# A DLRM tower on one core: the last tile's pair copies and first layer taken by halves of its samples, and five smaller moves

## The diff under test

The first-layer products of the last tile run in two groups of 64 samples (`h` = 0: quarters 0 and 2; `h` = 1: quarters 1 and 3), the first as soon as its quarters are out; the copies are ordered by quarter, and part of quarter 0 (and 2) is copied in full at the half of the last `gram`. Ten matmuls on the identity between the last tile's dense products are gone. `relu2(2)` stands ahead of `turned_out(16)`. `turn(8)` stands ahead of `layer1(0, 0)`. VectorE makes 3 instead of 4 one-hot chunks in units 0 and 8, 4 instead of 3 in unit 9, ScalarE the rest. Unit 0 runs the first three chunks of both tables ahead of the fourth. The separate copies that repeat the first turned group (`repeat`) are gone: `turned_out` copies it twice from PSUM. ScalarE copies the dense rows one unit earlier.

```diff
-DVE_CHUNKS = [4, 3, 4, 3, 4, 3, 4, 3, 4, 3]
+DVE_CHUNKS = [3, 3, 4, 3, 4, 3, 4, 3, 3, 4]
-WARM_UPS = [2, 3, 10]
+WARM_UPS = [2, 3]
             def look_up(u):
                 if u == 0:
-                    for part in range(PARTS):
+                    for chunks in (range(DVE_CHUNKS[0]), range(DVE_CHUNKS[0], HALF_CHUNKS)):
                         for b in range(SIDE):
-                            unit_part(u, b, part)
+                            unit_part(u, b, 0, chunks)
+                    for b in range(SIDE):
+                        unit_part(u, b, 1)
...
-                if t <= 1:
-                    pe.wait_ge(again_set, t + 1)
...
+            def last_layer1_pairs(t, c, h):
+                into = last_hid1_ps[c].rearrange("p (a h n) -> p a h n", h=BESIDE, n=LANE)[:, :, h, :]
+                for s in range(SLOTS):
+                    half = pairs[t % 2][:, s, :].rearrange("p (a h n) -> p a h n", h=BESIDE, n=LANE)[:, :, h, :]
+                    last = nc.tensor.matmul(into, w1_sb[:, s, c * P:(c + 1) * P], half, start=False,
+                                            stop=(h == BESIDE - 1 and s == SLOTS - 1))
+                if h == BESIDE - 1:
+                    last.then_inc(hid1_done, 1)
...
+            turn(8)
             layer1(0, 0)
-            turn(8)
             layer1(0, 1)
...
             pe.wait_ge(y_out, 3)
-            keep_warm(WARM_UPS[2])
             layer1_dense(3, CHUNKS1 - 1, last_hid1_ps[CHUNKS1 - 1])
-            pe.wait_ge(pairs_out_v, 4)
-            pe.wait_ge(pairs_out_s, 8)
-            for c in range(CHUNKS1):
-                layer1_pairs(3, c, last_hid1_ps[c])
+            for h in range(BESIDE):
+                pe.wait_ge(pairs_out_v, 4 + h)
+                pe.wait_ge(pairs_out_s, 7 + h)
+                for c in range(CHUNKS1):
+                    last_layer1_pairs(3, c, h)
             last_layers(3)
...
             def turned_out(k):
                 dve.wait_ge(turn_done, k + 1)
-                bring_out_turned(nc.vector.tensor_copy, k).then_inc(turn_out_v, 1)
+                last = bring_out_turned(nc.vector.tensor_copy, k)
+                if TURNS[k][1] == 0:
+                    last = bring_out_turned(nc.vector.tensor_copy, k, AGAIN)
+                last.then_inc(turn_out_v, 1)
...
             def last_pairs_out(t):
                 dve.wait_ge(gram_half_done, 1)
                 dve.wait_ge(hid1_done, CHUNKS1 * (t - 1))
-                for q in (0, 1):
-                    bring_out_under(nc.vector.tensor_copy, t, q, 0, LANE // 2)
+                bring_out_under(nc.vector.tensor_copy, t, 0, 0, LANE // 2).then_inc(under_out_v, 1)
+                dve.wait_ge(under_out_v, 2 * t + 1)
+                bring_out_over(nc.vector.tensor_copy, t, 0, 0, LANE // 2)
                 dve.wait_ge(gram_done, t + 1)
-                for q in (0, 1):
-                    bring_out_under(nc.vector.tensor_copy, t, q, LANE // 2).then_inc(under_out_v, 1)
-                for q in (0, 1):
-                    dve.wait_ge(under_out_v, 2 * t + q + 1)
-                    last = bring_out_over(nc.vector.tensor_copy, t, q)
-                last.then_inc(pairs_out_v, 1)
+                bring_out_under(nc.vector.tensor_copy, t, 0, LANE // 2).then_inc(under_out_v, 1)
+                dve.wait_ge(under_out_v, 2 * t + 2)
+                bring_out_over(nc.vector.tensor_copy, t, 0, LANE // 2).then_inc(pairs_out_v, 1)
+                bring_out_under(nc.vector.tensor_copy, t, 1).then_inc(under_out_v, 1)
+                dve.wait_ge(under_out_v, 2 * t + 3)
+                bring_out_over(nc.vector.tensor_copy, t, 1).then_inc(pairs_out_v, 1)
-            repeat(0)
...
-            first_turned_out(12)
+            turned_out(12)
             turned_out(14)
+            relu2(2)
             turned_out(16)
-            relu2(2)
             last_pairs_out(3)
...
-                if u == UNITS - 3:
+                if u == UNITS - 4:
                     act.wait_ge(dense_in, 16)
```

More of the change, by code:

```diff
@@ L147, in dlrm_tower @@
         ident_set = sem("ident_set")
-        again_set = sem("again_set")
         one_set = sem("one_set")
@@ L251, in lookup_bank, with unit_part @@
                 return lookup_ps[n % 2][:, 0:samples(n) // STEP, :]
-            def unit_part(u, b, part):
+            def unit_part(u, b, part, chunks=range(HALF_CHUNKS)):
                 m, h = u // 2, u % 2
@@ L260, in unit_part @@
                     pe.wait_ge(low_set, SIDE * u + b + 1)
-                for c in range(HALF_CHUNKS):
+                for c in chunks:
                     if part == 0 and b == 0 and c < DVE_CHUNKS[u]:
@@ L484, in bring_out_under, with bring_out_over @@
             return last
-        def bring_out_over(copy, t, q):
+        def bring_out_over(copy, t, q, n0=0, n1=LANE):
             for g in range(QUAD):
-                last = bring_out_columns(copy, t, q, g, OVER_LANES[g], OVER[g])
+                last = bring_out_columns(copy, t, q, g, OVER_LANES[g], OVER[g], n0, n1)
             return last
@@ L532, in _ @@
                         turned_out(k)
[L534 to L537, removed]
             def rest_onehot(u):
@@ L561, in pairs_out @@
                 last.then_inc(pairs_out_v, 1)
[L563 to L566, removed]
             def last_pairs_out(t):
@@ L570, in last_pairs_out @@
                 dve.wait_ge(hid1_done, CHUNKS1 * (t - 1))
-                for q in (0, 1):
-                    bring_out_under(nc.vector.tensor_copy, t, q, 0, LANE // 2)
+                bring_out_under(nc.vector.tensor_copy, t, 0, 0, LANE // 2).then_inc(under_out_v, 1)
+                dve.wait_ge(under_out_v, 2 * t + 1)
+                bring_out_over(nc.vector.tensor_copy, t, 0, 0, LANE // 2)
                 dve.wait_ge(gram_done, t + 1)
-                for q in (0, 1):
-                    bring_out_under(nc.vector.tensor_copy, t, q, LANE // 2).then_inc(under_out_v, 1)
-                for q in (0, 1):
-                    dve.wait_ge(under_out_v, 2 * t + q + 1)
-                    last = bring_out_over(nc.vector.tensor_copy, t, q)
-                last.then_inc(pairs_out_v, 1)
-            repeat(0)
+                bring_out_under(nc.vector.tensor_copy, t, 0, LANE // 2).then_inc(under_out_v, 1)
[4 more added lines that the diff above has]
+                bring_out_over(nc.vector.tensor_copy, t, 1).then_inc(pairs_out_v, 1)
             rest_onehot(UNITS - 2)
             rest_onehot(UNITS - 1)
-            repeat(1)
             turned_out(6)
             pairs_out(0)
-            first_turned_out(8)
+            turned_out(8)
             pairs_out(1)
@@ L699, in last_pairs_out @@
                 act.wait_ge(hid1_done, CHUNKS1 * (t - 1))
-                for q in (2, 3):
-                    bring_out_under(nc.scalar.copy, t, q, 0, LANE // 2)
+                bring_out_under(nc.scalar.copy, t, 2, 0, LANE // 2).then_inc(under_out_s, 1)
+                act.wait_ge(under_out_s, 2 * t + 1)
+                bring_out_over(nc.scalar.copy, t, 2, 0, LANE // 2)
                 act.wait_ge(gram_done, t + 1)
[L703 to L707, removed]
+                bring_out_under(nc.scalar.copy, t, 2, LANE // 2).then_inc(under_out_s, 1)
+                act.wait_ge(under_out_s, 2 * t + 2)
+                bring_out_over(nc.scalar.copy, t, 2, LANE // 2).then_inc(pairs_out_s, 1)
+                bring_out_under(nc.scalar.copy, t, 3).then_inc(under_out_s, 1)
+                act.wait_ge(under_out_s, 2 * t + 3)
+                bring_out_over(nc.scalar.copy, t, 3).then_inc(pairs_out_s, 1)
             pairs_of(0, 2)
```

## The computation

```python
e = jnp.stack([tbl_f[ids[:, f]] for f in range(26)], axis=1)      # 512 x 26 x 128
combined = jnp.concatenate([dense[:, None, :], e], axis=1)        # 27 features
inter = jnp.einsum('bfd,bgd->bfg', combined, combined)
iu, ju = jnp.triu_indices(27, k=1)                                # 351 pairs
h = jnp.concatenate([inter[:, iu, ju], dense], axis=1)            # 512 x 479
h = jnp.maximum(h @ W_top1 + b_top1, 0.0)                         # 512
h = jnp.maximum(h @ W_top2 + b_top2, 0.0)                         # 256
y = h @ W_top3                                                    # 1
```

## Where the time went without the edit

| what | value |
|---|---|
| median of 3 runs | 108.66 us (108.45 to 108.93) |
| the profiled execution's own time; its span | 108.98 us; 107.1 us |
| TensorE busy | 98.6 us (92%) |
| VectorE / ScalarE / GpSimd busy | 67.9 / 60.0 / 64.5 us |
| `gram` products (L324), 128x64 weights, 54 columns, x512 | 16.2 us busy |
| chain that ended last, by engine | PE 66%, DVE 14%, ACT 14%, issue 3% |
| granted TensorE clock, all stretches read | 1.00 |

### One profiled run, no edit

How to read it: one execution, slowest core, us unless ns; L and a number is a source line. 1 busy time by engine, 2 the same in 40 slices (tenths; PEclk the granted TensorE clock), 3 DMA queues, 4 the chain that set the end, 5 groups by cost and what they waited for, 6 DMA issues and landing times.

```text
span 107.1 us, 2624 instructions
## 1 busy us (share of the span) xinstructions
PE 98.6 (92%) x1040; PEld 86.9 (81%) x1040; DVE 67.9 (63%) x160; ACT 60.0 (56%) x149; POOL 64.5 (60%) x71
## 2 busy tenths in 40 slices
PE   3999999999999899699989999899998996996992
PEld 3647888888888689589989999699996994995990
DVE  3499999999899688990974069500796023498000
ACT  5438639749839958610993068640785312487232
POOL 2777877777877777887777777777777700000000
DMA  2889999998997136922211221211222100000000
GB/s 52 286 249 350 368 371 344 323 356 226 330 317 246 54 71 198 244 78 57 58 49 49 72 57 49 55 49 49 55 64 57 51 24 0 6 6 0 0 0 1
DMA packets 7249, 14.12 MB, mean 132 GB/s; under 512 B 2115, under 2 KB 2115, under 8 KB 7238
## 3 DMA queue, kind: packets, MB, share of 16 engines
q1 hardware_dynamic: 5046, 9.71, 27.0%
q0 software_dynamic: 2048, 4.20, 14.6%
q10 hardware_dynamic: 144, 0.05, 0.2%
HBM read 13.96 MB, written 0.00 MB: 130 GB/s over the span
## 4 chain that ended last, share of the span: by engine, by line
PE 66%; DVE 14%; ACT 14%; issue 3%; POOL 1%; DVEq 0%; POOLq 0%; ACTq 0%
PE gram_ps L266 28%; PE gram_ps L324 15%; DVE pairs L479 12%; PE hid_ps L338 9%; ACT pairs L479 4%; PE turn_ps L304 3%; ACT parts L620 2%; PE turn_ps L338 2%; PE hid_ps L333 2%; ACT onehot L637 2%; DVE hid L549 2%; PE hid_ps L370 2%; PE hid_ps L360 2%; ACT distance L634 2%; PE gram_ps L378 1%
## 5 line engine op out<-in xcount | busy, mean ns | idle before, releaser
L242 POOL DMA_INDIRECT rows<-tbl,index x64 | 63.8, 996 | 20.5 <-issue 19.2
L266 PE MATMUL gram_ps<-onehot,parts 128*128 128x512 f32 (+1 forms) x160 | 37.8, 391 | 1.5 <-ACT onehot L637 1.3
L266 PEld LDWEIGHTS gram_ps<-onehot,parts 128*128 128x128 f32 x160 | 28.7, 196 | 8.3 <-ACT onehot L637 1.9
L479 DVE COPY pairs<-gram_ps 12x128 f32<-12x128 f32 (+2 forms) x72 | 19.3, 268 | 17.4 <-PE gram_ps L324 16.3
L479 ACT COPY pairs<-gram_ps 12x128 f32<-12x128 f32 (+2 forms) x72 | 17.7, 246 | 14.6 <-PE gram_ps L324 13.6
L524 DVE TENSOR_SCALAR onehot<-ids_sb,row_id 128x1024 fp32r<-128x1024 int32 (+2 forms) x35 | 23.6, 712 | 2.0 <-PE gram_ps L266 1.5
L324 PEld LDWEIGHTS gram_ps<-feat 128*64 128x64 f32 x512 | 15.7, 138 | 0.9 <-issue 0.6
L324 PE MATMUL gram_ps<-feat 128*64 128x54 f32 x512 | 16.2, 222 | 0.2 <-issue 0.2
L338 PE MATMUL hid_ps<-pairs,w_sb 128*128 128x128 f32 x112 | 14.7, 276 | 0.3 <-ACT pairs L479 0.3
L528 DVE TENSOR_TENSOR parts<-table_sb,parts 128x512 fp32r<-128x512 f32 x20 | 13.5, 679 | 0.7 <-ACT parts L620 0.7
L338 PEld LDWEIGHTS hid_ps<-pairs,w_sb 128*128 128x128 f32 x112 | 13.5, 192 | 0.5 <-DVE pairs L479 0.5
(11 more groups left out here) (43 smaller groups left out, 58.0 us busy)
## 6 DMA issues: line engine op xcount, KB each, us to landing
table_sb<-padded SPq DMA_DIRECT2D x20, 256.0 KB, 6.0
ids_sb<-ids_rows SPq DMA_DIRECT2D x4, 512.0 KB, 6.9
w_sb<-w SPq DMA_DIRECT2D x5, 256.0 KB, 4.0
rows<-tbl,index POOLq DMA_INDIRECT x64, 3.5
w_sb<-w SPq DMA_DIRECT2D x1, 512.0 KB, 4.4
dense_rows<-dense_t SPq DMA_DIRECT2D x1, 256.0 KB, 6.8
dense_sb<-dense_pair_columns SPq DMA_DIRECT2D x1, 256.0 KB
index<-ids ACTq DMA_DIRECT2D x1, 52.0 KB, 1.8
```

Source lines behind the costliest of these rows:

```text
L242: pool.indirect_dma_start(rows[:, t, n, :], None, tables[f], bass.IndirectOffsetOnAxis(ap=index[:, t, f:f + 1], axis=0),).then_inc(gathere ...
L266: last = nc.tensor.matmul(lookup_bank(n), parts[u % 2][:, part, b, c * DIM:(c + 1) * DIM], onehot[u % 2][:, c, b, 0:samples(n)].rearrange( ...
L479: return copy(to.rearrange("p (i j) n -> p i j n", j=2), source.rearrange("p n i j -> p i j n"))
```

## Forecast, written ahead of the run

TensorE was taken to bound the kernel nearly everywhere. From 108.66 us, 1.9 us before the last gram and 1.8 us at the end gave 105.0, taken as 105.2 us for new waits; 80% range 104.3 to 106.8 us.

## Measured

The edit saved 1.0% of the run time.

| | before | after |
|---|---|---|
| median | 109.45 us, 12 runs (108.45 to 109.94) | 108.75 us, 12 runs (107.59 to 115.56) |
| ratio | 1 | 0.990 (95% interval 0.986 to 0.994) |
| profiled execution; its span | 108.98 us; 107.1 us | 107.59 us; 105.8 us |
| TensorE busy | 98.6 us (92%) | 99.9 us (94%) |
| VectorE / ScalarE / GpSimd busy | 67.9 / 60.0 / 64.5 us | 67.5 / 61.8 / 64.1 us |

Four of the 12 executions after the change took 114 to 116 us at a granted clock of 0.94; the ratios and the experiments' times leave such executions out, and the median of the other eight is 108.2 us. By the ratio the change is worth about 1.1 us (0.6 to 1.5), where 3.5 us were forecast. Both 108.2 and 108.75 us lie above the forecast range, which ends at 106.8 us. The profiled execution after the change, 107.59 us, is the fastest of its 12, so its rows show the change at its best.

A forecast was written before the change was run, and what follows sets the result against it.

The forecast's parts named there:

- 64 columns should cost about 0.06 us: Last tile's layer one: an instruction with 64 moving columns takes about 0.06 us against 0.11 for 128, 1.9 us a half.
- term of 1.8 us for the end: After the last gram: layer one's first half hides behind the copies, only the second stays; 1.8 us less.
- A rival named: Last tile's layer one: 64 columns cost as much as 128, the end loses 0.9 us, time 107.7 us; no chance given.
- The other rival: Last layers: without ten warming matmuls TensorE runs at half rate, costing about 3 us, ending near 109.8 us; no chance given.
- the two stalls: Lookup units 7 and 9: TensorE's waits of 0.36 and 0.90 us for ScalarE one-hots give 0.9 us.
- unit 0: First lookup unit: a gain of 0.2 us.
- `turn(8)` moved into a gap: Ahead of layer one of tile 0: turn(8) fills a 0.5 us TensorE gap, gaining 0.4 us.
- the pair copies keep their time: Last tile: copies end 4.3 us after gram as before; quarters 0 and 2 are out 2.4 us before that.
- the gathers cap the lead: Before the last turns: the last gather lands unmoved at 87.3 us, so about 1.3 of 1.5 us gained passes.
- the relu taken ahead of a copy: After layer two of the third tile: relu2(2), put ahead of the copy, starts 0.6 us sooner.

## Afterwards

### Why the prediction was wrong

The main cause of the measured outcome: the change wins about 1.7 to 2.5 us ahead of the last tile's `gram` and gives 1.2 us back behind it, because splitting the last tile's first layer into two groups of 64 samples nearly doubled its time on TensorE, from 3.84 to 7.35 us. I had forecast a gain at both places, 1.9 and 1.8 us. That the kernel would get faster was right; the amount, 1.1 us by the ratio of 0.990 instead of 3.5, was not.

- **Failed: "64 columns should cost about 0.06 us".** The whole term of 1.8 us for the end, one half of the layer hidden behind the copies and the other half costing 1.9 us, hung on it. I put series of 16 float32 matmuls behind the last layer of the changed kernel, with weights and moving operands of several widths. There one instruction of 64 moving columns with 128 columns of weights costs 0.11 us, what one of 128 columns costs to within 0.01 us; 96 and 32 columns cost the same, and only 256 cost more (0.22 us). Below 128 moving columns the weights set the pace: with 64 columns of weights the same 64 moving columns took 0.056 us. The layer's pair products so took 7.35 us instead of 3.84; 2.4 us of it ran under the copies, 5.0 us stayed behind them. With the end change alone the kernel took 1.4% longer (111.0 against 109.3 us); with all but the end change it took 1.9% less (107.2 us). These two add up to a gain of about 0.4 us, the whole change won 1.1; each of the two is known to about 0.7 us only, so the difference is within the noise.
- **Where the estimate came from.** I took 0.032 us from the products of `gram`, whose weights are 64 columns wide, and doubled it for weights of 128. But successive products of `gram` go to alternating halves of the array's columns, and such a pair overlaps: in the series put behind the kernel, 64 columns of weights against 64 moving columns took 0.033 us in alternating halves and 0.056 us in one. The right starting point was 0.056, which gives 0.11 for 128 columns of weights. The Trainium skill, "TensorE: Matmul & The Clock Gate", section "LDWEIGHTS (loading the stationary operand)", puts a load at its columns divided by 1.2, in nanoseconds: an estimate of 107 ns for 128 columns and 53 ns for 64. The measured 111 and 56 ns per instruction agree. On the alternating halves, the Trainium skill, "TensorEngine Tiling (Array Packing)", section "Key Properties", says that different tiles can load weights and multiply in parallel; 33 against 56 ns agrees with that.
- **A rival named, but mispriced.** The prediction said that if 64 columns cost as much as 128, the end would lose 0.9 us and the time be 107.7 us. The mechanism is the one that was found. Its price does not follow from the prediction's own figures: two halves of 3.8 us, less 2.4 us hidden, leave 5.2 us where 3.8 stood, a loss of 1.4 us and a time of 108.2 us. The end lost 1.2 us. The rival's 107.7 us, a gain of 1.0 us over the 108.66 us on which the prediction stood, comes close to the measured gain of 1.1 us (from 109.45 us, the median before over all 12 executions) partly by luck, since the loss was put 0.3 us too low. The forecast range ended at 106.8 us and had no place for this rival.
- **The other rival fell.** It said that TensorE runs the last layers at half rate without the ten warming matmuls. With four of them put back, so that TensorE was busy until the first half, the halves took 3.74 and 3.57 us, against 3.78 and 3.57 without, and the time was the same within the noise (ratio 0.9885 against 0.990). In the changed kernel the 128-column products of layer two, right behind, ran 16 in 2.00 us, against 1.95 before.
- **Held for the two stalls, missed for unit 0: the lookups.** I forecast 0.9 us from two stalls of 0.36 and 0.90 us, in which TensorE waited for one-hots of ScalarE, and 0.2 us from the new order in the first lookup unit. Both stalls vanished, and the first `gram` began 1.4 us sooner, 0.5 us more than the stalls' term. The new order gave nothing: the first 48 lookup matmuls took 13.65 us instead of 13.62.
- **Held: `turn(8)` moved into a gap, 0.4 us.** By the second `gram` the lead over the kernel before had grown from 1.42 to 1.87 us. It stayed there up to layer two of the third tile.
- **Held: the pair copies keep their time.** The 24 copies of VectorE for the last tile took 6.17 us instead of 6.15, and quarter 0 was out 2.4 us ahead of the rest.
- **Held, but it varies: the gathers cap the lead.** I forecast that the last gather would not move and leave 1.3 us of the lead, and that the relu taken ahead of a copy would add 0.6. In the profile of the changed kernel, its fastest execution of twelve, the last gather was issued 0.45 us earlier than in the one before, TensorE hardly waited, and the last `gram` began 2.55 us sooner, 0.7 us of it by the relu. With the end put back the gather was issued at 85.18 us instead of 84.39, TensorE waited 1.01 us, and `gram` began 1.7 us sooner. Two more kernels with the same moves, one with four warming matmuls and one with the matmul series behind it, were like the second: a wait of 0.9 us, and 1.8 us. The forecast 1.9 us lies between.

### What to carry to other kernels

Before splitting a matmul's moving columns to start sooner, ask what paces it: here, with float32 weights of 128 columns, 32 to 128 moving columns cost the same (0.11 us), so halves double the work, and a split pays only if more than half of the doubled work hides; of 7.35 us only 2.4 did. A split in which each weight is still loaded once, by output chunk or by contraction slot, should keep the cost; that was not tried here. Take the unit cost from an instruction that is alike in weight width, moving width and place in the array; products in alternating column halves of the array overlap, and one then looks little more than half as dear as it is in a single half (0.033 against 0.056 us).

### What the runs showed of the hardware

- With 128 columns of weights, a float32 instruction took 0.11 us for 32, 64, 96 and 128 moving columns alike and 0.22 us for 256. The moving operand in one run of 64 or in two runs of 32 made next to no difference (3.54 and 3.58 us for 32 instructions).
- TensorE came to its steady pace of lookup matmuls at different times in kernels that are alike up to there. The first 48 took 13.62 us in the kernel before and 14.48 us in the same kernel with another end. Of the microseconds from 10 to 11 and 11 to 12, the profile counts 5 and 6 matmuls in the one and 4 and 4 in the other, and 6 in each from 13 to 14 us, while the granted clock reads 1.00 (2.4 GHz) throughout in both. Why was not tried.
